# Expert list of 48 places, three per expert, walked through three weight buffers in turn; first transposes ahead of other x loads

## The diff under test

The list gets 48 places. If no expert needs more than three tiles, expert e has the places 3e to 3e+2, whatever its count; otherwise the places are dense as before. Places are walked in order, and the buffer changes every three places. Experts 0, 1 and 2 are loaded ahead, and buffers change their positions in SBUF. The vector operations that make the list are rewritten. At the start the transposes of x tile 0 are issued before x tiles 2 and 3, and those of tile 1 before x tiles 4 to 7.

```diff
-LA, LB, LC = 16, 15, 16
-NTL = LA + LB + LC
+PER = 3
+NBUF = 3
+NTL = PER * E
 def walk():
-    order = [(0, 0, 0), (1, 0, NTL - 1)]
-    for k in range(LB):
-        order += [(0, k + 1, k + 1), (1, k + 1, NTL - 2 - k), (2, k, LA + k)]
...
+    place_of = [(n // PER % NBUF, n // PER // NBUF * PER + n % PER) for n in range(NTL)]
+    following = [n + 1 if n % PER < PER - 1 else n + 1 + PER * (NBUF - 1) for n in range(NTL)]
+    return place_of, [m if m < NTL else None for m in following]
...
-        gu_w, dn_w = zip(stream("sa", off_w), stream("sc", off_c), stream("sb", off_o))
+        gu_w, dn_w = zip(stream("sa", off_w), stream("sb", off_c), stream("sc", off_o))
...
         def sp_prog(sp):
-            for n, (lo, hi) in enumerate(XG):
-                if n >= 2:
-                    sp.wait_ge((d_wk, d_wv)[n - 2], 16)
+            def first_x(lo, hi):
                 for t in range(lo, hi):
                     sp.dma_start(out=xs(t), in_=xr[:, t, :]).then_inc(d_x[t], 16)
+            first_x(0, 2)
...
             turn(0)
+            sp.wait_ge(d_wk, 16)
+            first_x(2, 4)
             turn(1)
+            sp.wait_ge(d_wv, 16)
+            first_x(4, NXS)
...
-                if n == NTL - 3:
+                if n == NTL - PER - 1:
                     for i in range(NXS):
                         sp.wait_ge(d_sp[i], 32)
                     for t in range(NT):
                         sp.dma_start(out=x_back[t], in_=xsp_d[t * 128:(t + 1) * 128, :]).then_inc(d_xb, 16)
...
         def pool_prog(gp):
...
                 if i == 1:
-                    load_gu(1, E - 1)
+                    load_gu(1, 1)
...
-                    load_dn(1, E - 1)
+                    load_dn(1, 1)
+                if i == NT:
+                    gp.wait_ge(s_wo, 2 * NT)
+                    gp.wait_ge(s_o, 2 * NT)
+                    load_gu(2, 2)
...
-            gp.wait_ge(s_wix, 6)
-            for st_ in range(2):
+            gp.wait_ge(s_wix, 5)
+            load_dn(2, 2)
+
+            def check_first(st_):
                 for done in (d_g0, d_g1, d_dn):
                     gp.wait_ge(done[st_], 16)
-            for n in (0, 1, 4):
                 for h in range(2):
-                    gather_gu(n, h)
-                gather_dn(n)
+                    gather_gu(PER * st_, h)
+                gather_dn(PER * st_)
+            check_first(0)
+            check_first(1)
...
+                if n == PER - 1:
+                    check_first(2)
                 if following[n] is not None:
                     for h in range(2):
                         gp.wait_ge(s_up, 2 * n + h + 1)
                         gather_gu(following[n], h)
...
         def dve_prog(ve):
...
-            ve.tensor_tensor(out=tbase, in0=tend, in1=nt, op=ALU.subtract)._wait_ge(s_ix, 4).then_inc(s_ix, 1)
+            ve.tensor_reduce(out=most[:, 0:1], in_=nt, axis=AX.X, op=ALU.max).then_inc(s_ix, 1)
+            ve.tensor_reduce(out=cb, in_=grid(E), axis=AX.X, op=ALU.add)._wait_ge(s_ix, 3).then_inc(s_ix, 1)
+            ve.tensor_scalar(out=most[:, 1:2], in0=most[:, 0:1], scalar1=float(PER), scalar2=None, op0=ALU.is_le
+                             )._wait_ge(s_ix, 4).then_inc(s_ix, 1)
+            ve.tensor_tensor(out=tbase, in0=iota_3, in1=cb, op=ALU.subtract)._wait_ge(s_ix, 5).then_inc(s_ix, 1)
+            ve.wait_ge(s_ix, 7)
+            ve.scalar_tensor_tensor(out=tbase, in0=tbase, scalar=most[:, 1:2], in1=cb, op0=ALU.mult, op1=ALU.add
+                                    ).then_inc(s_ix, 1)
...
```

More of the change, by code:

```diff
@@ L21 @@
 NXS = 8
-XG = ((0, 1), (1, 2), (2, 4), (4, 8))
 EW = 128
-LA, LB, LC = 16, 15, 16
-NTL = LA + LB + LC
+PER = 3
+NBUF = 3
+NTL = PER * E
 NH2 = 2
@@ L100, in build @@
         iota_m = place("iota_m", E, F32)
+        iota_3 = place("iota_3", E, F32)
+        step_e = place("step_e", E, F32)
+        most = place("most", 2, F32)
         iota_n = place("iota_n", NTL, F32)
@@ L206, in build @@
         end_e = top[0]
[L207 to L212, removed]
+        x_back = [gu_w[1][:, 2048 * t:2048 * (t + 1)].bitcast(F32) for t in range(8)] + [
+            dn_w[1][:, 2048 * t:2048 * (t + 1)].bitcast(F32) for t in range(4)] + [
+            gu_w[2][:, 2048 * t:2048 * (t + 1)].bitcast(F32) for t in range(4)]
+        y_in = [gu_w[2][:, 1024 * k:1024 * (k + 1)] for k in range(8, 16)] + [
+            dn_w[2][:, 1024 * k:1024 * (k + 1)] for k in range(8)] + [
+            gu_w[0][:, 1024 * k:1024 * (k + 1)] for k in range(16)]
         assert max(end_a, end_e) <= nc.sbuf_usable_end, (end_a, end_e)
-        order, following = walk()
+        place_of, following = walk()
         s_iota = sem("s_iota")
@@ L338, in build @@
         TV_RUN = 12
-        IX_EXP, IX_ONE = 8, 9
         def tv(t, step):
@@ L345, in loads_before @@
         def loads_before(n):
-            st_, r, _ = order[n]
-            return r + (1 if st_ == 2 else 2)
+            return place_of[n][1] + 2
         def sp_prog(sp):
-            for n, (lo, hi) in enumerate(XG):
-                if n >= 2:
-                    sp.wait_ge((d_wk, d_wv)[n - 2], 16)
+            def first_x(lo, hi):
                 for t in range(lo, hi):
                     sp.dma_start(out=xs(t), in_=xr[:, t, :]).then_inc(d_x[t], 16)
+            first_x(0, 2)
             sp.wait_ge(s_cst, 4)
@@ L391, in sp_prog @@
             for n in range(NTL):
-                tile = order[n][2]
+                tile = n
                 sp.wait_ge(s_de[0], n + 1)
@@ L426, in pool_prog @@
             gp.iota(iota_m, [[EW, E]], channel_multiplier=0,
+                    allow_small_or_imprecise_dtypes=True).then_inc(s_con, 1)
+            gp.iota(iota_3, [[PER, E]], channel_multiplier=0,
                     allow_small_or_imprecise_dtypes=True).then_inc(s_con, 1)
@@ L476, in gather_gu @@
             def gather_gu(n, h):
-                st_, _, tile = order[n]
+                st_, tile = place_of[n][0], n
                 gp.indirect_dma_start(
@@ L831, in gate_up @@
             def gate_up(n, g):
-                st_ = order[n][0]
+                st_ = place_of[n][0]
                 grp = 2 * n + g
@@ L1086, in top_spot @@
                                      op0=ALU.is_equal)._wait_ge(s_spot, 6 * n + 3).then_inc(s_spot, 1)
-            ve.wait_ge(s_con, 7)
+            ve.wait_ge(s_con, 8)
             for t in range(NT):
@@ L1095, in dve_prog @@
                              op0=ALU.is_gt).then_inc(s_mask, 1)
-            ve.memset(epv[:, LA:LA + 1], -1.0).then_inc(s_ltri, 1)
-            ve.memset(epv[:, NTL - 1:NTL], float(E - 1)).then_inc(s_ltri, 1)
+            ve.memset(step_e[:, 0:1], 0.0).then_inc(s_ltri, 1)
+            for b in range(1, NBUF):
+                ve.memset(epv[:, PER * b:PER * b + 1], float(b)).then_inc(s_ltri, 1)
             ln_stats(0)
@@ L1163, in dve_prog @@
                                 top_spot(i - 3)
-            nt, tend, tbase = [cnt3[:, E * w:E * (w + 1)] for w in range(3)]
+            nt, cb, tbase = [cnt3[:, E * w:E * (w + 1)] for w in range(3)]
             def grid(n):
@@ L1172, in dve_prog @@
                              in1=iotaE2[:, 0:E].unsqueeze(2).to_broadcast([128, E, E]),
-                             op=ALU.is_le).then_inc(s_ltri, 1)
+                             op=ALU.is_lt).then_inc(s_ltri, 1)
             one3 = oneh.rearrange("p (n e) -> p n e", e=E)
@@ L1178, in dve_prog @@
             ve.tensor_reduce(out=nt, in_=grid(E), axis=AX.X, op=ALU.add)._wait_ge(s_ix, 1).then_inc(s_ix, 1)
-            ve.wait_ge(s_ltri, NT + 4)
+            ve.wait_ge(s_ltri, NT + 5)
             ve.tensor_tensor(out=grid(E), in0=nt.unsqueeze(1).to_broadcast([128, E, E]),
@@ L1182, in dve_prog @@
                              )._wait_ge(s_ix, 2).then_inc(s_ix, 1)
-            ve.tensor_reduce(out=tend, in_=grid(E), axis=AX.X, op=ALU.add)._wait_ge(s_ix, 3).then_inc(s_ix, 1)
-            ve.tensor_tensor(out=tbase, in0=tend, in1=nt, op=ALU.subtract)._wait_ge(s_ix, 4).then_inc(s_ix, 1)
-            ve.tensor_tensor(out=grid(NTL), in0=tend.unsqueeze(1).to_broadcast([128, NTL, E]),
-                             in1=iota_n.unsqueeze(2).to_broadcast([128, NTL, E]), op=ALU.is_le).then_inc(s_ix, 1)
@@ new lines, in dve_prog @@
+            ve.wait_ge(s_ix, 8)
+            ve.tensor_tensor(out=grid(NTL), in0=tbase.unsqueeze(1).to_broadcast([128, NTL, E]),
+                             in1=iota_n.unsqueeze(2).to_broadcast([128, NTL, E]), op=ALU.is_le).then_inc(s_ix, 1)
+            ve.scalar_tensor_tensor(out=step_e[:, 1:E], in0=tbase[:, 0:E - 1], scalar=16.0, in1=tbase[:, 1:E],
+                                    op0=ALU.add, op1=ALU.subtract).then_inc(s_ix, 1)
+            ve.wait_ge(s_ix, 10)
+            ve.tensor_tensor(out=one3, in0=grid(NTL), in1=step_e.unsqueeze(1).to_broadcast([128, NTL, E]),
+                             op=ALU.mult).then_inc(s_ix, 1)
@@ L1199, in dve_prog @@
```

(18 more changed lines are left out.)

## What the kernel has to compute

```python
x = x + delta_net(layernorm(x), Wq, Wk, Wv, Wbeta, b_beta, Wout)      # 16 heads of 64, a scan over 2048 tokens
h = layernorm(x)
top_vals, top_idx = top_k(h @ Wg.T + bg, 2)                           # 16 experts, 2 per token
cw = scatter(softmax(top_vals), top_idx)
gu = h @ Wgu[e] + bgu[e]                                              # 1024 x 2048 per expert
gate, up = minimum(gu[..., ::2], 7), clip(gu[..., 1::2], -7, 7)
gated = (up + 1) * gate * sigmoid(1.702 * gate)
x = x + sum_e cw[:, e] * (gated @ Wd[e] + bd[e])                      # 1024 x 1024 per expert
```

## The kernel as it stood

| | before |
|---|---|
| median of 3 runs | 1637.36 us |
| the profiled execution's own time / its span | 1630.77 us / 1629.2 us |
| spans of the 8 cores | 1629.2, 1598.9, 1584.0, 1570.6, 1576.9, 1565.9, 1582.6, 1572.5 us |
| TensorE busy (matmuls) / weight loads | 1128.9 us (69%) / 865.6 us (53%) |
| VectorE / ScalarE / GpSimd busy | 812.4 (50%) / 502.8 (31%) / 296.9 us (18%) |
| software DMA queue | 142.52 MB, 51.1% of 16 engines |
| hardware DMA queue | 56.77 MB, 11.5% |
| one half of an expert's gate and up weights, in SBUF | 2048 KB |

### One profiled run, no edit

How to read it: one execution, slowest core, us unless ns; L and a number is a source line. 1 busy time by engine, 2 the same in 40 slices (tenths; PEclk the granted TensorE clock), 3 DMA queues, 4 the chain that set the end, 5 groups by cost and what they waited for, 6 DMA issues and landing times.

```text
span 1629.2 us, 46120 instructions; the slowest of 8 cores (1565.9 to 1629.2 us)
## 1 busy us (share of the span) xinstructions
PE 1128.9 (69%) x19337; PEld 865.6 (53%) x19474; DVE 812.4 (50%) x2011; ACT 502.8 (31%) x1205; POOL 296.9 (18%) x312
## 2 busy tenths in 40 slices
PE   0288786888878887543388679969967859666720
PEld 0066564666655665431266557757746747555610
DVE  1066575666766776336045435635533525333338
ACT  0044453444544544221033223313322313222210
POOL 1010011111111111100422223313321313111025
PEclk9989898899999999765599899989988979878875
DMA  9712611112121112950856978997999999999889
GB/s 173 151 22 45 128 45 44 44 45 44 45 45 32 32 32 51 143 86 33 134 106 124 167 145 174 170 169 136 191 182 163 182 175 183 179 176 175 166 284 342
DMA packets 73992, 202.25 MB, mean 124 GB/s; under 512 B 44528, under 2 KB 45040, under 8 KB 66368
## 3 DMA queue, kind: packets, MB, share of 16 engines
q0 software_dynamic: 29344, 142.52, 51.1%
q1 hardware_dynamic: 44448, 56.77, 11.5%
HBM read 671.29 MB, written 33.44 MB: 433 GB/s over the span
## 4 chain that ended last, share of the span: by engine, by line
PE 43%; DMA 20%; DVE 11%; issue 11%; another core or an unknown queue 5%; ACT 5%; POOL 2%; SPq 2%; POOLq 0%; ACTq 0%; DVEq 0%
PE pb L845 8%; PE pb L847 8%; PE pb L866 7%; DMA sb_gu<-wgu,wpi_i 6%; DMA sc_gu<-wgu,wpi_i 5%; PE pb L666 5%; DMA sa_gu<-wgu,wpi_i 4%; PE pb L674 3%; DMA wv_sb<-wv 2%; SPq L364 2%; DVE tt L930 2%; PE pb L578 2%; DVE vch L968 2%; PE pb L556 1%
## 5 line engine op out<-in xcount | busy, mean ns | idle before, releaser
L1262 DVE TENSOR_SCALAR g<-pb,bias_f 128x128 bf16<-128x128 f32 x376 | 105.6, 344 | 343.1 <-PE pb L845 338.1
L1434 ACT ACTIVATE u<-pb,bias_f 128x128 bf16<-128x128 f32 x376 | 107.2, 368 | 455.7 <-PE pb L847 455.7
L845 PE MATMUL pb<-hxT,sa_gu 128*128 128x128 bf16 x1024 | 131.6, 231 | 54.3 <-DMA sa_gu<-wgu,wpi_i 41.1
L930 DVE TENSOR_TENSOR tt<-pb,tt 128x512 bf16<-128x512 f32 x160 | 109.7, 686 | 106.9 <-PE pb L578 90.7
L845 PE MATMUL pb<-hxT,sc_gu 128*128 128x128 bf16 x1024 | 130.4, 229 | 36.5 <-DMA sc_gu<-wgu,wpi_i 34.0
L845 PE MATMUL pb<-hxT,sb_gu 128*128 128x128 bf16 x960 | 123.3, 231 | 44.8 <-DMA sb_gu<-wgu,wpi_i 43.3
L847 PE MATMUL pb<-hxT,sa_gu 128*128 128x128 bf16 x1024 | 131.6, 231 | 12.3 <-issue 12.2
L459 POOL TENSOR_TENSOR tt<-mt,idrep 128x512 bf16<-128x512 bf16 x32 | 36.8, 1151 | 559.6 <-DVE mt L984 559.6
L1330 ACT ACTIVATE mm<-pb 128x512 bf16<-128x512 f32 x160 | 95.0, 594 | 138.6 <-PE pb L556 132.4
L845 PEld LDWEIGHTS pb<-hxT,sa_gu 128*128 128x128 bf16 x1024 | 106.5, 104 | 57.5 <-issue 56.1
L847 PE MATMUL pb<-hxT,sc_gu 128*128 128x128 bf16 x1024 | 130.7, 229 | 4.8 <-issue 4.8
(11 more groups left out here) (212 smaller groups left out, 2344.7 us busy)
## 6 DMA issues: line engine op xcount, KB each, us to landing
oed<-outst SPq DMA_DIRECT2D x47, 256.0 KB
x<-x SPq DMA_DIRECT2D x16, 512.0 KB, 5.1
xsp<-x SPq DMA_DIRECT2D x16, 512.0 KB
sc_gu<-wgu POOLq DMA_DIRECT2D x2, 2048.0 KB
hs<-h2b SPq DMA_DIRECT2D x16, 256.0 KB, 2.3
sa_gu<-wgu POOLq DMA_DIRECT2D x2, 2048.0 KB
sa_gu<-xsp SPq DMA_DIRECT2D x8, 512.0 KB, 7.2
out<-sa_gu SPq DMA_DIRECT2D x8, 512.0 KB
```

The costliest lines, as they stand in the source:

```text
L845: mg = pe.matmul(psum[2 * g][:, f * EW:(f + 1) * EW], gu_w[st_][:, w0:w0 + 128], rhs, start=first, stop=last)
L930: ve.tensor_tensor(out=acc, in0=psum[BC][:, :], in1=acc, op=ALU.add)._wait_ge(s_Tm, lvl(t, k, sub) + 1).then_inc(s_Te, 1)
L1262: ve.tensor_scalar(out=g1[g][:, f * EW:(f + 1) * EW], in0=psum[2 * g][:, f * EW:(f + 1) * EW], scalar1=bias_f[n % 2][:, 4 * g + f:4 * g + ...
L1434: ac.activation(out=u1[g][:, f * EW:(f + 1) * EW], in_=psum[2 * g + 1][:, f * EW:(f + 1) * EW], func=AF.Identity, bias=bias_f[n % 2][:, 8 ...
```

## Expected

The prediction took the expert stage to decide, bounded by DMA transfers at 183 GB/s. From 1629 us it subtracted 142 (stage), 20 (start) and 5 (index chain): 1462, read as 1464 us, range 1425 to 1515.

## Measured

Change in run time: +6.8%.

| | before | after |
|---|---|---|
| median (4 runs each) | 1639.38 us | 1750.12 us (1744.31 to 1754.36) |
| ratio, with its 95% interval | | 1.068 [1.0636, 1.0724] |
| span of the profiled slowest core | 1629.2 us | 1748.7 us |
| spans of the cores | 1565.9 to 1629.2 us | 1704.2 to 1748.7 us |
| stage of the experts in it | 784 to 1561: 777 us | 791 to 1687: 896 us |

The page after, in 40 slices of 43.7 us. Up to the last four slices the DMA digits in the second half are 5 to 7, where they were mostly 9 before, and the MB of the software queue have fallen (142.52 to 130.21). Less is moved, and slower.

The account below looks back on a forecast made before the run.

Parts of the forecast that it names:

- 13 loads of 7.9 MB at 183 GB/s, 43 us per expert, 635 us for the stage: Expert stage: 28 us until the first weight half is free, 559 us of transfers, 38 us last expert, 10 us allowance; 142 less.
- 10 us for imperfect overlap: Expert stage: allowance added to 625 us, with 43 us of transfers per expert against 38 us of TensorE for three places.
- 20 us at the start, by issuing the first transposes ahead of other loads of x: Start: the first tile's transposes, occupying 27.8 us behind x loads and weights, should end earlier, saving 20 us.
- 5 us from the list of places: Index chain: losing two or three vector operations and a 5.7 us wait should save 5 us.
- The tail of 68 us stays: After the expert stage: the tail was taken as unchanged at 68 us.
- A smaller spread between cores: Across cores: each now has the same list of 48, so the spread should shrink; no size given.
- The strongest way to slower, near 1740 us: Expert stage: cores demand weights in the same bursts, rate falls to 120 GB/s, stage lasts 911 us; chance of slower 0.01.

## Review

### Why the prediction was wrong

The main cause of the 7% is that TensorE waits, at the third place of an expert, for empty gathers: weight gathers whose index is out of bounds because the weights are already in the buffer. The chain of waits has this 13 times, once behind each of the 13 loads of the stage. The prediction gave these gathers no term, as if what moves nothing took no time. But each is a request in GpSimd's DMA queue behind the full ones, and TensorE waits for its completion. Before the change a buffer was used every third place, and an empty down gather had about 31 us to come through. With three places of one expert in a row the third place needs its down gather 6.7 us after the request, and 4.2 MB of gate and up weights for another buffer are asked for just ahead of it; its gate and up gathers stand behind 2.1 MB in the same way. TensorE waited 169.2 us for down weights (14.6 before), the DMA share in the stage fell from 0.84 and 0.99 to 0.67 and 0.61, an expert took 57.5 us and the stage 896 us where it had taken 777.

Three kernels show it, run on one chip beside a kernel before of 1621.82 us. With the 96 empty gathers of the second and third places taken out, the kernel took 1511.93 us. With them issued again into scratch tiles and not waited for, it took 1533.17 us. With TensorE waiting for them, it took 1721.42 us.

Point by point:

- *13 loads of 7.9 MB at 183 GB/s, 43 us per expert, 635 us for the stage.* The step that failed is the overlap: the 635 us have only 10 us for imperfect overlap, as if the DMA engines would stay full, and nothing for the wait for empty gathers. The stage took 896 us, 261 more. The bytes were right (the software queue moved 130.21 MB instead of 142.52), and the rate was there: 197 GB/s in one of the waits of TensorE. Without the empty gathers of the second and third places the stage took 675 us (773.7 to 1449.0), still 40 more than forecast. About 22 of these lie ahead of the first load of the stage, which was asked for 49.7 us into it and not 28, mostly as TensorE first waited 18.8 us for an empty gather of the first expert. In the rest, gathers of token rows, asked for behind the same loads, made TensorE wait some 50 us.
- *20 us at the start, by issuing the first transposes ahead of other loads of x.* It was 8.5 us: they were issued 25.1 us earlier, but the slowest took 49.2 us to land (32.3 before), beside weight loads at a DMA share of 0.99. Which of the loads held them back was not tried.
- *5 us from the list of places.* Wrong in sign. The read of the token table took 27.0 us instead of 4.0, as expert 2's gate and up load had been asked for ahead of it. In the kernel without these empty gathers it took 26.4 us, and 2.2 us when that load was moved behind it. The total stayed (1517.04 against 1511.93 us), since the load then delayed the first place.
- *The tail of 68 us stays.* It was 61 us, and 58 us without the empty gathers.
- *A smaller spread between cores.* This held: 44.5 us between the fastest and the slowest core instead of 63.3.
- *The strongest way to slower, near 1740 us.* The number came close (1750.12 us), the reason did not: it had the rate drop to 120 GB/s because the cores ask together, so that it came close is chance. With the empty gathers removed all cores still ask for the same loads in the same order, and it ran at 162 to 186 GB/s.

The Trainium skill, "DMA: Bandwidth & Descriptors", section "Two DMAs through the same engine are not ordered", states that descriptors start in order within one queue of one DMA engine. The traces show landings and not starts, and they fit: an empty gather behind 4.2 MB came through after 18.9 us. The section "Issuing engines are not separate DMA queues" of the same page states that transfers started by different engines run on the same 16 DMA engines and interleave. That fits the slow transposes and the table read, both issued by SyncE beside GpSimd's loads; only for the table read was the load moved away, and it then took 2.2 us instead of 26.4.

### What to carry to other kernels

A transfer that may turn out empty still has its place in the queue, and here whoever waited for it waited for what was asked for ahead of it (18.9 us behind 4.2 MB). So count what is queued ahead of it, and how long its reader can do without it, and not its own bytes. A new order of work changes that distance even where it moves fewer bytes. If the DMA engines and the matrix engine are both well below full in a stage that one of them should bound, look for a wait that makes them take turns.

### What the runs showed of the hardware

- The 96 empty gathers came as 13,825 more packets (75082 against 61257), 13,824 of them under 512 B (46192 against 32368), 144 for each gather, and they added only 0.06 MB to the software queue.
- The page's "HBM read" was 696.71 MB in the changed kernel, 294.06 MB without the empty gathers and 294.85 MB with empty gathers of 64 B rows. The 402.6 MB between are 96 x 4.19 MB, the size in float32 that each of the wide gathers would have had. With the narrow ones, waited for, the kernel still took 1721.42 us, so this figure is not what cost the time; whether the chip reads those bytes at all stays open.
- The granted clock differed between executions of one kernel. With one gather per expert and expert 2 loaded late, one execution had a mean clock of 0.83 to 0.85 on all 8 cores and took 1528.88 us; the three others had 0.89 to 0.91 and took 1509.65 to 1518.96 us. Why is not shown.
